# The last value block of an image ahead of the next image's second scores

## The edit

In the turn of image t, TensorE does value block 2 of image t-1 first, ahead of the scores of pair 1 (before, it stood behind these and the transposed scores of pair 0). ScalarE does the copy out of that block ahead of both exponentials of pair 0 (before, behind them). All instructions stay the same in number and form; turn 0 has no image before it.

```diff
@@ TensorE
             def attend(t, u, heads, tokens, landed, before=True):
+                if before:
+                    image_values(t - 1, 1 - u, 2)
                 image_scores(t, u, 1)
                 image_scores_t(t, u, 0, first=not before)
-                if before:
-                    image_values(t - 1, 1 - u, 2)
                 image_scores(t, u, 2)
@@ ScalarE
             def attend(t, u, heads, tokens, before=True):
-                image_exponentials(t, u, 0, first=not before)
                 if before:
                     image_attended(t - 1, 1)
+                image_exponentials(t, u, 0, first=not before)
                 if heads:
                     tokens_t(t + 1)
```

## The computation

```python
tokens = einsum('npi,di->npd', patches, W_map) + b_map       # 64 images of 196 patches
x = layernorm over the whole image (tokens)                  # one mean, one variance an image
q, k, v = per-head linear maps of x                          # 12 heads of 16
att = softmax(einsum('bshd,bthd->bhst', q, k) / sqrt(16))    # 198 tokens as held, 2 blocks of 99
msa = einsum('bhst,bthd->bshd', att, v)
h = tokens + msa
```

## Baseline

| | before |
|---|---|
| time, median of 3 (lowest to highest) | 4325.51 us (4325.51 to 4325.73) |
| the profiled execution's own time, its span | 4327.99 us, 4326.2 us |
| TensorE matmul (PE) busy | 3811.0 us, 88% of the span |
| VectorE (DVE), ScalarE (ACT) busy | 2810.2 us (65%), 2096.1 us (48%) |
| chain that ended last | PE 60%, DVE 17%, ACT 12%, issue 8% |
| from 54 to 1700 us, about the image stage: PE, DVE, ACT busy | 1455.88, 1058.12, 844.54 us |

### Profiler output for the unedited kernel

One profiled execution on the slowest core, in us unless ns is written; L12 is line 12 of the kernel. 1 busy time (PEld: TensorE's weight loads), 2 busy tenths in 40 slices (PEclk: granted clock), 3 DMA queues, 4 the chain that ended last, 5 costly groups with the idle time before them and its releaser, 6 DMA issues.

```text
span 4326.2 us, 96761 instructions
## 1 busy us (share of the span) xinstructions
PE 3811.0 (88%) x32119; PEld 3292.3 (76%) x32119; DVE 2810.2 (65%) x8464; ACT 2096.1 (48%) x5026; POOL 488.1 (11%) x475
## 2 busy tenths in 40 slices
PE   6898999899989986888898889888988889888887
PEld 5677777777777775777787878877878778777787
DVE  4666666666666665676666666766666667666665
ACT  3455555555555554444454444444544445445443
POOL 1100000000000001011111111111111101111111
PEclk8999999999999998999999999999999999999998
DMA  2110110010001000000000000000000000000000
GB/s 67 46 28 28 34 29 28 28 35 28 28 28 35 28 28 12 9 5 5 11 5 11 5 5 11 5 5 11 5 11 5 5 11 5 6 10 5 11 3 6
DMA packets 61315, 74.20 MB, mean 17 GB/s; under 512 B 9010, under 2 KB 47819, under 8 KB 61274
## 3 DMA queue, kind: packets, MB, share of 16 engines
q1 hardware_dynamic: 61274, 73.67, 6.4%
HBM read 54.18 MB, written 19.46 MB: 17 GB/s over the span
## 4 chain that ended last, share of the span: by engine, by line
PE 60%; DVE 17%; ACT 12%; issue 8%; POOL 1%; DVEq 1%; DMA 0%; ACTq 0%; SPq 0%; POOLq 0%
PE bank L864 7%; PE bank L480 6%; PE bank L866 6%; PE bank L865 6%; PE bank L882 5%; DVE row_max L1464 5%; PE bank L697 3%; PE bank L578 3%; PE bank L584 2%; PE bank L506 2%; PE bank L753 2%; ACT work_r L988 2%; ACT work L1141 2%; DVE work L1703 2%; PE bank L795 2%
## 5 line engine op out<-in xcount | busy, mean ns | idle before, releaser
L864 PE MATMUL bank<-work_r,w_up_hi 97*128 97x384 f32 (+1 forms) x1848 | 694.6, 376 | 134.7 <-DVE work L1703 100.7
L1196 ACT ACTIVATE work<-bank 128x384 f32<-128x384 f32 (+1 forms) x693 | 335.2, 490 | 682.5 <-PE bank L866 561.0
L865 PE MATMUL bank<-work_r,w_up_hi 97*128 97x384 f32 (+1 forms) x1848 | 659.5, 357 | 0.0
L866 PE MATMUL bank<-work_r,w_up_lo 97*128 97x384 f32 (+1 forms) x1848 | 658.4, 356 | 0.0
L1006 ACT ACTIVATE work<-bank 99x396 f32<-99x396 f32 x768 | 346.6, 501 | 541.0 <-PE bank L584 540.2
L1703 DVE TENSOR_TENSOR work<-work,bank 128x384 f32<-128x384 f32 (+1 forms) x462 | 255.6, 553 | 451.4 <-PE bank L866 306.7
L864 PEld LDWEIGHTS bank<-work_r,w_up_hi 97*128 97x128 f32 (+1 forms) x1848 | 366.1, 198 | 204.2 <-DVE work L1703 146.8
L1464 DVE TENSOR_REDUCE row_max<-bank 99x2 bf16<-99x396 f32 x768 | 401.6, 564 | 112.5 <-PE bank L567 107.4
L1316 POOL TENSOR_TENSOR work<-work 128x384 f32<-128x384 f32 (+1 forms) x231 | 237.4, 1038 | 1211.6 <-ACT work L1196 1211.6
L866 PEld LDWEIGHTS bank<-work_r,w_up_lo 97*128 97x128 f32 (+1 forms) x1848 | 368.7, 200 | 3.7
L865 PEld LDWEIGHTS bank<-work_r,w_up_hi 97*128 97x128 f32 (+1 forms) x1848 | 369.2, 200 | 2.5
(11 more groups left out here) (177 smaller groups left out, 7348.8 us busy)
## 6 DMA issues: line engine op xcount, KB each, us to landing
work<-in_x SPq DMA_DIRECT2D x64, 588.0 KB
h_dram<-work SPq DMA_DIRECT2D x64, 148.5 KB
work<-h_dram SPq DMA_DIRECT2D x198, 48.0 KB, 2.1
out<-work SPq DMA_DIRECT2D x198, 48.0 KB, 1.9
work<-in_w_up SPq DMA_DIRECT2D x4, 648.0 KB
w_down_sb<-in_w_down SPq DMA_DIRECT2D x1, 672.0 KB
work<-in_w_map SPq DMA_DIRECT2D x1, 576.0 KB
w_qkv_sb<-in_w_qkv SPq DMA_DIRECT2D x1, 436.5 KB
```

Of the source, the lines that this page charges most:

```text
L864: pe.matmul(dst, w_up_hi[:, half, at:at + m], xh[half], start=(half == 0), stop=False)
L865: pe.matmul(dst, w_up_hi[:, half, at:at + m], xl[half], start=False, stop=False)
L866: last = pe.matmul(dst, w_up_lo[:, half, at:at + m], xh[half], start=False, stop=(half == 1))
L1196: act.activation(dst, bank[6 + n % 2][0:m, 0:GC], ACT.Copy).then_inc(copied, 1)
```

## Forecast, written ahead of the run

The prediction took VectorE, not TensorE, to set the order at an image's end. It summed 4325.5 + 0.4 to about 4326 us, and took 4325.6 us, range 4318 to 4331.

## Measured

Change in run time: +1.2%.

| | before | after |
|---|---|---|
| time, median (lowest to highest) | 4325.62 us (4325.51 to 4325.77) | 4378.52 us (4376.95 to 4381.22) |
| ratio, 95% interval | | 1.0122 (1.011 to 1.0134) |
| the profiled execution's own time, its span | 4327.99 us, 4326.2 us | 4381.22 us, 4379.4 us |

A forecast was written before the change was run, and what follows sets the result against it.

The forecast's parts named there:

- VectorE sets the order: At an image's end, VectorE's maxima and layer norm, not TensorE, release the scores of pair 2, still at 838.08.
- The block fits into the first wait: At an image's end, the 0.88 us value block fills TensorE's 0.48 us wait; scores of pair 1 start 0.4 us later.
- the second wait grows by as much: TensorE's wait ahead of the scores of pair 2 becomes about 1.1 us in place of 0.59.
- Nothing on the chain moves: At an image's end, later scores of pair 1 have over 1 us of slack; time stays same, chance 0.83.
- ScalarE's copy moves without effect: The copy out leaves ScalarE earlier, but transposes reading it stand behind the scores of pair 2: no gain.
- It would be faster if part of the 0.48 us came back: If the chain is read wrongly, part of TensorE's first wait at an image's end is regained; chance of faster 0.09.
- near the last image up to 0.4 us could be lost: Near the last image, with no layer norm ahead of its second maxima, the delay costs at most 0.4 us in all.
- It would end slower if the longer pause made the next matmuls slower: TensorE's matmuls behind the pause slow down: 0.2 us in each of 63 images, 4338 us; chance of slower 0.08.

## Looking back

### Why the prediction was wrong

The main cause: TensorE's two waits at an image's end, 0.48 and 0.59 us, became one pause of 1.39 us. Behind it the granted clock fell to 0.50 in 35 of 57 images, which took 26.89 us in the mean in place of 25.38. 35 x 1.51 = 52.9 us, of 53 us measured. With eight idle transposes in the pause the changed kernel took 4326.35 us, against 4329.01 us for the kernel before on the same chip: the loss was gone.

- *VectorE sets the order: maxima, the layer norm's scale, the maxima of pair 1, then the scores of pair 2.* Right. The second scores moved without any effect on the maxima that read them, and the scores of pair 2 started 4.15 us behind those of pair 0 in both kernels.
- *The block fits into the first wait, since its operands are there; the second wait grows by as much, to about 1.1 us.* Right in kind. The block ran directly behind the scores of pair 0, but the grown wait was 1.39 us: the scores of pair 1 took 0.65 us in place of 0.91, as they no longer stood still between their halves. So more waiting than the two marked gaps moved into the pause. Whether 1.1 us would have been harmless in this order isn't shown; behind four idle transposes, pauses of 1.05 to 1.16 us were.
- *Nothing on the chain moves, so the time stays at about 4326 us.* The step that failed. It sums durations as if they stayed what they were. That holds while the clock is up: the 22 images behind whose pause it stayed up take 25.38 us, as before. It fails in the others, where the matmuls behind the pause run at half speed while they are on the chain: in one such image, from the scores of pair 2 to the projections, 4.09 us in place of 2.54.
- *ScalarE's copy moves without effect.* Right. With TensorE's part of the change alone the kernel lost as much (4380.41 us, ratio 1.0117; the whole change 1.0122). With ScalarE's new order, but the value block between the scores of pair 1 and the transposed scores, so that the waits stayed two, it took 4329.56 us, against 4329.01 us for the kernel before on that chip.
- *It would be faster if part of the 0.48 us came back; near the last image up to 0.4 us could be lost.* The first did not happen: images at the full clock took 25.38 us in both kernels. Of the second nothing can be said: the 35 images leave 0.3 us of the difference between the spans.
- *It would end slower if the longer pause made the next matmuls slower: 0.2 us in each of 63 images, 4338 us, with a chance of 0.08.* The mechanism was the right one, and its term was mis-sized: 1.51 us in 35 images in place of 0.2 in 63. The 0.2 was taken from no row. The trace of the kernel before had the price, in its first four images, where TensorE waits longer at this same place. Here are the first of them, and the layer norms' scales around the image behind the fourth wait:

```profile
85.11 1.13 PE L567 MATMUL bank<-work_r 128*99 128x198 f32 x4 [4.26 <-DVE row_max L1464]
86.04 1.49 PE L609 MATMUL bank<-ident_sb,work 128*99 128x128 f32 x6
...
175.42 0.62 DVE L1435 SCALAR_TENSOR_TENSOR work<-work,rstd 99x384 f32<-99x384 f32 x1
...
202.33 0.62 DVE L1435 SCALAR_TENSOR_TENSOR work<-work,rstd 99x384 f32<-99x384 f32 x1
...
227.72 0.62 DVE L1435 SCALAR_TENSOR_TENSOR work<-work,rstd 99x384 f32<-99x384 f32 x1
```

The six transposes take 1.49 us behind a pause of 4.26 us, and 0.82 us in the steady images. The image behind the fourth such pause takes 202.33 - 175.42 = 26.91 us, and the next one 227.72 - 202.33 = 25.39: a fall costs about 1.5 us. Had every one of the 63 images been hit, that would have been some 95 us (an estimate from these rows: 63 x 1.52). Read ahead of the result, this would have shown what a fall of the clock costs here, though not that 1.39 us is enough.

### What to carry to other kernels

A wait that moves is not neutral on TensorE. Here two short pauses kept the clock up where one pause, with the same work in the same 4.15 us (from the scores of pair 0 to those of pair 2), let it fall in 35 of 57 images, and the matmuls behind the pause paid. Ahead of such a move, look in the trace for the longest pause in the steady part and for what matmuls take behind longer ones, and price the rival at that. Where an order must leave a long pause, split it with work that is at hand (the block behind the scores of pair 1 cost nothing here), or fill it with idle transposes; and read the granted clock over the stretch, since the page's digit of 9 hides a fall from 1.00 to 0.96. Look at several images too: one alone can be among those that were not hit.

### What the runs showed of the hardware

Behind a pause of 1.39 to 1.41 us the granted clock fell to half in 35 of 57 images of the changed kernel and in 34 with TensorE's part alone. Pauses of 1.05 to 1.16 us with four transposes ahead of them, and pairs of 0.48 and 0.59 us, left the mean granted clock at 1.00 from 200 to 1660 us, with no image hit. The length of the pause alone does not decide: with the value block between the scores of pair 1 and the transposed scores, where the pauses are 0.48 and 0.42 us, the clock still fell in one image of 57, behind the pause of 0.48 us. The time lost in an image that was hit lies not in the pause, whose end came no later, but in the work behind it: in one such image 4.09 us in place of 2.54, 1.55 us more, between the scores of pair 2 and the projections. The Trainium skill, "TensorE: Matmul & The Clock Gate", section "A second HAM failure mode: psum-queue depth-cycling", tells of a kernel whose short pauses between groups of matmuls made the clock swing between its two levels. The traces here agree in part: with one pause of 1.39 to 1.41 us an image the clock swung (0.96 in the mean), and with the pause split or filled the mean was 1.00.

What picks the images that are hit isn't shown. The pause is the same in all, and most hits come in runs of three images, with one or three misses between, in both kernels that have them.
